# Graph attention on one core: ScalarE's copies of the value weight placed between the tiles of two other weights

## The chip, the cores and the metric

One core of a Trainium2 chip runs the kernel. The metric is the device time of one execution in microseconds (us). Engines are named TensorE (PE in the profile), VectorE (DVE), ScalarE (ACT), GpSimd (POOL) and SyncE (SP, which here only issues DMAs).

## The reference

`x` is (16, 512, 512), `adj` (512, 512) with zeros and ones, and the four weights are 512 by 512, all float32. For each of the 16 batches `h = x[b]`:

```
z_l = h @ W_lang.T
z_g = h @ W_grav.T
v   = h @ W_V.T
A_l = maximum(cosine(z_l, z_l), 0) without its diagonal
A_g = exp(-|z_g[n] - z_g[m]|^2 / (2 sigma^2)) without its diagonal
K_l, K_g = A * adj, each row divided by its sum
K   = w_l * K_l + (1 - w_l) * K_g          (w_l = sigmoid(gate_logit), sigma = exp(log_sigma))
out[b] = layernorm(h + (K @ v) @ W_O.T)
```

The kernel forms `W_V` times `W_O^T` once, as `wvo`, and `u = h @ wvo`, so that `K @ u` is the term that is added to `h`.

## The kernel before, in words

**Precision.** Every float32 matrix product is made of three passes over operands that are split in a high part (a copy rounded to fp32r, written by ScalarE) and a low part (the operand less its high part, written by VectorE, or by GpSimd for the value weight). `product_step` (lines 331 to 335) issues the passes high by high, high by low and low by high for one slice of 128 of the contraction; a product of 128 by 512 has four slices, so 12 matmuls.

**Tiling.** All matrices lie as four row tiles of 128 partitions by 512 elements. Eight PSUM banks of 128 by 512 are used as `g_bank` (4) and `ring` (4). Each product claims the next bank of the ring once the one before in it is evacuated (semaphore `evacuated`).

**Order of work.** There is no planner. Each engine has an order written out by hand, and semaphores between them. A prologue (lines 265 to 273, 374 to 430, 563 to 601, 768 to 800 and 1147 to 1161) loads and turns the weights and the first batch; then `all_batches` runs 14 batches of the `BATCH` list and a last piece for the last two (`LAST`).

The prologue, by engine:

- SP (lines 265 to 276) issues in this order: x of batch 0 in four pieces; W_lang into `ag`; W_V into `xb` (named `wv_nat`, semaphore `wv_loaded`); W_O in four block transfers of 128-byte pieces into `mask_r` (named `wo_blocks`); the two scalars; the adjacency into `mask`. Then it waits until the value weight's low parts are done (`wv_split`), and loads x of batch 1 in four transfers over `xb`. ScalarE issues the four pieces of W_grav at line 569.
- TensorE turns x, W_grav and W_lang with transposes into `g_bank` in the order of `START` (line 56): xT 0, wgT 0, xT 1, wgT 1, ..., wgT 3, then wlT 0 to 3. A tile's bank is free when VectorE has written its low part (`start_evacuated`). Between them it runs the steps of the first projection zg; the last step stands behind the four wlT tiles. Then come the products of `PROLOGUE` (line 58) without zg: zl 0 to 2, wvo 0 to 3, zl 3, u 0 to 3. Ahead of zl 0 it waits for the last wlT tile, ahead of wvo 0 for `wv_split` and `whole_split` at 4 (lines 422 and 423).
- ScalarE writes the high part of each `START` tile (line 584), then those of the products (`split_hi`, line 575). Behind zg 3 stand the value weight's four high parts (line 591) and, between them, those of the turned output weight (`whole_hi_part`, line 580); then the two exponentials of the scalars.
- VectorE writes the low parts of the `START` tiles (line 771) and of the products (`split_lo`, line 746), both from a PSUM bank and a high part in SBUF. Behind zg 3 it turns W_O out of `wo_blocks` into the two buffers of `whole` (`whole_transpose`, line 756) and subtracts the high part (`whole_lo_part`, line 760); both operands of line 760 lie in SBUF. The third and the fourth turn wait until a buffer of `whole` is free.
- GpSimd builds the identity, writes the value weight's low parts (line 1154, each behind `wv_hi`), and clears the mask's diagonal once the adjacency has landed (line 1158).

In the trace buffers bear the name of the memory: the value weight's parts are `u_odd_hi` and `u_odd_lo` (`wv` is `u[1]`), its source `xb`, the turned output weight `kT_hi` and `kT_lo` (`woT` is `kT`).

```
wg_nat, wl_nat, wo_blocks, wv_nat, wv, woT = al, ag, mask_r, xb, u[1], kT
...
pe.wait_ge(wv_split, T)
pe.wait_ge(whole_split, T)
```

Of the kernel before, what the change touches and what calls it, by code (L numbers as in the profile page):

```python
# [35 lines left out]
ACT = mybir.ActivationFunctionType  # L36
# [65 lines left out]
def graph_attention(nc, x, adj, w_lang, w_grav, w_v, w_o, gate_logit, log_sigma, out):  # L102
    B, N, D = x.shape
    T = N // P
# [14 lines left out]
    with ExitStack() as ctx:  # L119
# [3 lines left out]
        def sem(name):  # L123
            return ctx.enter_context(nc.semaphore(name))

        def hi_lo(name):
            return sb(name + "_hi", [P, T, D], F32R), sb(name + "_lo", [P, T, D], F32R)

        wgT, wlT, wvo = hi_lo("wgT"), hi_lo("wlT"), hi_lo("wvo")
# [35 lines left out]
        wg_nat, wl_nat, wo_blocks, wv_nat, wv, woT = al, ag, mask_r, xb, u[1], kT  # L165
# [11 lines left out]
        wl_loaded, wo_loaded, wv_loaded = sem("wl_loaded"), sem("wo_loaded"), sem("wv_loaded")  # L177
# [6 lines left out]
        wv_hi, wv_split = sem("wv_hi"), sem("wv_split")  # L184
# [378 lines left out]
        def _(act):  # L563
# [8 lines left out]
            def split_hi(bank, ready, pair, i):  # L572

                act.wait_ge(stream_ready, ready)
                nc.scalar.activation(pair[0][:, i, :], bank[:, :], ACT.Copy).then_inc(hi_written, 1)  # L575

            def whole_hi_part(b, k, pair):

                act.wait_ge(whole_transposed, b * T + (k + 1))
                nc.scalar.activation(pair[0][:, k, :], whole[:, k % 2, :], ACT.Copy).then_inc(whole_hi, 1)  # L580

            for n, (kind, k) in enumerate(START):
                act.wait_ge(start_ready, n + 1)
                nc.scalar.activation({"xT": xT, "wgT": wgT, "wlT": wlT}[kind][0][:, k, :], g_bank[n % T][:, :],
                                     ACT.Copy).then_inc(start_hi, 1)
            for n, (kind, i) in enumerate(PROLOGUE):
                split_hi(ring[n % RING], n + 1, {"zg": zg, "zl": zl, "wvo": wvo, "u": u[0]}[kind], i)
                if (kind, i) == ("zg", T - 1):
                    act.wait_ge(wv_loaded, 16)
                    for k in range(T):  # L590
                        nc.scalar.activation(wv[0][:, k, :], wv_nat[:, k, :], ACT.Copy).then_inc(wv_hi, 1)
                        if k:
                            whole_hi_part(0, k - 1, woT)
                    whole_hi_part(0, T - 1, woT)
                    act.wait_ge(scalars_loaded, 32)
                    nc.scalar.activation(gate_exp, gate_in, ACT.Exp, scale=-1.0).then_inc(scalar_exps, 1)
                    nc.scalar.activation(sigma, sig_in, ACT.Exp).then_inc(scalar_exps, 1)
# [144 lines left out]
        def _(dve):  # L742
# [62 lines left out]
            class Steps:  # L805
# [12 lines left out]
                def diagonals(self, db, rows_done, factor, col, done, row_tiles=range(T), turned=None):  # L818

                    for i in row_tiles:  # L820
                        dve.wait_ge(rows_done, self.rows(db, i))
                        nc.vector.scalar_tensor_tensor(
                            out=diag_out[:, i, :], in0=g_bank[i][:, i * P:(i + 1) * P], scalar=factor,
                            in1=ident[:, :], op0=ALU.mult, op1=ALU.mult, accum_out=col[:, i:i + 1])\
                            .then_inc(done, 1)
                        if turned is not None:
                            mine = [s for s, (a, _) in enumerate(OFF_BLOCKS) if a == i]
                            j0 = OFF_BLOCKS[mine[0]][1]
                            nc.vector.transpose(
                                off_wide.rearrange("p (d s i) -> p s d i", d=QN, i=Q)[:, mine[0]:mine[-1] + 1],  # L830
                                g_bank[i][:, j0 * P:(j0 + len(mine)) * P]).then_inc(turned, 1)
# [391 lines left out]
```

## Time and profile before

| what | us |
|---|---|
| median of 3 runs | 971.78 |
| lowest and highest of the 3 | 970.88, 973.36 |
| the profiled execution, its own time | 969.48 |
| its span, first to last instruction | 967.7 |
| busy: TensorE, VectorE, ScalarE, GpSimd | 956.3, 701.2, 323.4, 147.6 |
| mean granted TensorE clock | 1.000 of full speed |

The profile is of one execution. A start time is counted from the first instruction of the span; a row of the order of time has a start, a duration, an engine, a line of the kernel, the tile written and the tiles read. Where a row has xN, it is N instructions with one duration from the first's start to the last's end. TensorE's matmuls overlap, so that one row's duration is longer than its distance to the next.

### The profile page before, as it was taken

How to read it: one execution, taken by the hardware profiler on the slowest of the kernel's cores; microseconds unless marked ns; L12 is line 12 of the kernel's file. 1: busy time of each engine (PE TensorE's matmuls, PEld its weight loads, DVE VectorE, ACT ScalarE, POOL GpSimd, SP SyncE). 2: the span in 40 equal slices, each digit the busy share in tenths (PEclk: the TensorE clock that was granted, in tenths of full speed). 3: DMA queues.
4: the chain of work that ended last, by engine and by line, in shares of the span. 5: the costliest groups of instructions: out<-in, count | busy, mean ns of one | idle time of the engine just before them, and what ended most of it. 6: DMA issues, size and time to landing. Idle time of an engine off the chain costs nothing.

```text
span 967.7 us, 13226 instructions
## 1 busy us (share of the span) xinstructions
PE 956.3 (99%) x4802; PEld 827.4 (86%) x4802; DVE 701.2 (72%) x1954; ACT 323.4 (33%) x632; POOL 147.6 (15%) x155
## 2 busy tenths in 40 slices
PE   9999999999999999999999999999999999999997
PEld 7788888988889888888888889888888988889885
DVE  4557858777786777858777786777858767685588
ACT  4334243232432424243232432424243232432331
POOL 0302111021200212111021200212111021200231
PEclk9999999999999999999999999999999999999999
DMA  8322353442535434353442535434353442533001
GB/s 217 87 53 75 110 134 109 121 144 80 137 98 125 148 95 113 117 126 117 121 141 83 136 99 124 147 96 119 110 123 120 120 139 86 136 99 120 1 23 66
DMA packets 215872, 106.78 MB, mean 110 GB/s; under 512 B 140544, under 2 KB 187648, under 8 KB 215808
## 3 DMA queue, kind: packets, MB, share of 16 engines
q1 hardware_dynamic: 189504, 92.04, 34.0%
q10 hardware_dynamic: 26304, 13.90, 4.9%
q8 instruction: 38, 0.62, 0.3%
q14 instruction: 26, 0.21, 0.1%
HBM read 63.44 MB, written 42.47 MB: 109 GB/s over the span
## 4 chain that ended last, share of the span: by engine, by line
PE 92%; DVE 4%; DMA 2%; issue 0%; ACT 0%; ACTq 0%; POOLq 0%; POOL 0%; SPq 0%; DVEq 0%
PE ring L333 23%; PE ring L335 22%; PE ring L334 22%; PE g_bank L333 8%; PE g_bank L335 8%; PE g_bank L334 8%; DMA k_turned<-ag 1%; DMA off<-off_turned 1%; PE g_bank L328 1%; DVE kT_lo L760 1%; DVE al L927 1%; DMA off_turned<-off 0%; DVE al L904 0%; DMA y<-in_x_dram 0%; PE ring L473 0%
## 5 line engine op out<-in xcount | busy, mean ns | idle before, releaser
L746 DVE TENSOR_TENSOR zg_lo<-ring,zg_hi 128x512 fp32r<-128x512 f32 x64 | 43.9, 689 | 101.8 <-ACT zg_hi L575 101.8
L1179 POOL TENSOR_TENSOR rstd<-var_eps,neg_half 128x1 f32<-128x1 f32 x64 | 41.5, 649 | 417.1 <-DVE var_eps L973 417.1
L333 PE MATMUL ring<-xT_hi,wgT_hi 128*128 128x512 f32 x256 | 101.9, 398 | 0.0
L333 PE MATMUL ring<-xT_hi,wlT_hi 128*128 128x512 f32 x256 | 101.1, 395 | 0.0
L334 PE MATMUL ring<-xT_lo,wgT_hi 128*128 128x512 f32 x256 | 100.1, 391 | 0.0
L335 PE MATMUL ring<-xT_hi,wgT_lo 128*128 128x512 f32 x256 | 99.8, 390 | 0.0
L334 PE MATMUL ring<-xT_lo,wlT_hi 128*128 128x512 f32 x256 | 99.7, 389 | 0.0
L335 PE MATMUL ring<-xT_hi,wlT_lo 128*128 128x512 f32 x256 | 99.7, 389 | 0.0
L333 PE MATMUL ring<-wvo_hi,xT_hi 128*128 128x512 f32 x256 | 99.7, 389 | 0.0
L335 PE MATMUL ring<-wvo_hi,xT_lo 128*128 128x512 f32 x256 | 99.6, 389 | 0.0
L334 PE MATMUL ring<-wvo_lo,xT_hi 128*128 128x512 f32 x256 | 99.6, 389 | 0.0
L1172 POOL TENSOR_TENSOR mask_r<-mask,row 128x512 f32<-128x512 f32 x63 | 80.2, 1307 | 52.3 <-DVE row L840 52.3
L333 PE MATMUL g_bank<-zl_hi 128*128 128x384 f32 (+1 forms) x256 | 79.2, 310 | 0.6 <-DVE ag L849 0.6
L333 PE MATMUL g_bank<-zg_hi 128*128 128x384 f32 (+1 forms) x256 | 79.2, 309 | 0.0
L335 PE MATMUL g_bank<-zg_hi,zg_lo 128*128 128x384 f32 (+1 forms) x256 | 79.1, 309 | 0.0
L335 PE MATMUL g_bank<-zl_hi,zl_lo 128*128 128x384 f32 (+1 forms) x256 | 79.1, 309 | 0.0
L334 PE MATMUL g_bank<-zg_lo,zg_hi 128*128 128x384 f32 (+1 forms) x256 | 79.0, 309 | 0.0
L334 PE MATMUL g_bank<-zl_lo,zl_hi 128*128 128x384 f32 (+1 forms) x256 | 79.0, 309 | 0.0
L746 DVE TENSOR_TENSOR zl_lo<-ring,zl_hi 128x512 fp32r<-128x512 f32 x64 | 43.4, 679 | 33.0 <-ACT zl_hi L575 32.9
L1166 POOL TENSOR_TENSOR r<-nsq_max,neg_half 128x4 f32<-128x4 f32 x16 | 16.9, 1056 | 324.7 <-DVE nsq_max L881 324.7
L575 ACT ACTIVATE zl_hi<-ring 128x512 fp32r<-128x512 f32 x64 | 37.7, 593 | 79.5 <-PE ring L335 79.4
L575 ACT ACTIVATE zg_hi<-ring 128x512 fp32r<-128x512 f32 x64 | 38.2, 597 | 67.0 <-PE ring L335 65.2
(126 smaller groups left out, 2213.4 us busy)
## 6 DMA issues: line engine op xcount, KB each, us to landing
xb<-in_x_dram SPq DMA_DIRECT2D x60, 256.0 KB, 4.6
out_dram<-y SPq DMA_DIRECT2D x60, 256.0 KB, 2.0
k_turned<-ag SPq DMA_DIRECT2D x56, 256.0 KB, 2.5
y<-in_x_dram SPq DMA_DIRECT2D x14, 1024.0 KB, 7.2
off_turned<-off SPq DMA_DIRECT2D x28, 384.0 KB, 2.3
al<-k_turned SPq DMA_DIRECT2D x112, 64.0 KB, 2.2
al<-k_turned ACTq DMA_DIRECT2D x112, 64.0 KB, 2.6
off<-off_turned SPq DMA_DIRECT2D x56, 96.0 KB, 2.3
```

Source lines behind the costliest of these rows:

```text
L328: last = nc.tensor.transpose(bank[:, j * P:(j + 1) * P], blk, ident[:, :])
L333: nc.tensor.matmul(psum, lh, rh, start=k == 0, stop=False)
L334: nc.tensor.matmul(psum, lh, rl, start=False, stop=False)
L335: return nc.tensor.matmul(psum, ll, rh, start=False, stop=k == T - 1)
L575: nc.scalar.activation(pair[0][:, i, :], bank[:, :], ACT.Copy).then_inc(hi_written, 1)
L746: nc.vector.tensor_tensor(pair[1][:, i, :], bank[:, :], pair[0][:, i, :].bitcast(F32), ALU.subtract).then_inc(evacuated, 1)
L760: nc.vector.tensor_tensor(pair[1][:, k, :], whole[:, k % 2, :], pair[0][:, k, :].bitcast(F32), ALU.subtract).then_inc(whole_split, 1)
L927: nc.vector.scalar_tensor_tensor(out=al[:, i, :], in0=al[:, i, :], scalar=scale_l[:, i:i + 1], in1=ag[:, i, :], op0=ALU.mult, op1=ALU.add) ...
L1166: nc.gpsimd.tensor_tensor(r[:, :], nsq_max[:, :], neg_half[:, :], ALU.pow).then_inc(r_ready, 1)
L1172: nc.gpsimd.tensor_tensor(mask_r[:, i, :], mask[:, i, :], row[:, :], ALU.mult)\
L1179: nc.gpsimd.tensor_tensor(rstd[:, i:i + 1], var_eps[:, i:i + 1], neg_half[:, 0:1], ALU.pow)\
```

## The change

ScalarE's four copies of the value weight into its high parts, with the wait for W_V's load, move from behind the fourth zg tile to ahead of the first wlT tile, that is between the tiles of the gravity weight and those of the language weight. The output weight's high parts, which stood between them, now follow each other behind zg 3. No other engine's order is changed.

```
             for n, (kind, k) in enumerate(START):
+                if (kind, k) == ("wlT", 0):
+                    act.wait_ge(wv_loaded, 16)
+                    for row_tile in range(T):
+                        nc.scalar.activation(wv[0][:, row_tile, :], wv_nat[:, row_tile, :], ACT.Copy)\
+                            .then_inc(wv_hi, 1)
                 act.wait_ge(start_ready, n + 1)
...
                 if (kind, i) == ("zg", T - 1):
-                    act.wait_ge(wv_loaded, 16)
                     for k in range(T):
-                        nc.scalar.activation(wv[0][:, k, :], wv_nat[:, k, :], ACT.Copy).then_inc(wv_hi, 1)
-                        if k:
-                            whole_hi_part(0, k - 1, woT)
-                    whole_hi_part(0, T - 1, woT)
+                        whole_hi_part(0, k, woT)
                     act.wait_ge(scalars_loaded, 32)
```

## Rows read from the trace of the kernel before

**Rows 1.** The page: busy us by engine, and shares of the last chain.
```profile
PE 956.3 (99%) x4802; PEld 827.4 (86%) x4802; DVE 701.2 (72%) x1954; ACT 323.4 (33%) x632; POOL 147.6 (15%) x155
...
PE 92%; DVE 4%; DMA 2%; issue 0%; ACT 0%; ACTq 0%; POOLq 0%; POOL 0%; SPq 0%; DVEq 0%
```

**Rows 2.** TensorE's waits, whole span: us in total, times, longest.
```profile
PE ring L333 <- DVE kT_lo L760: 2.0, 1, 2.0
...
PE ring L333 <- DVE kT_lo L746: 1.0, 1, 1.0
```

**Rows 3.** TensorE in order of time: start us, us, engine, line, tile.
```profile
22.13 0.19 PEld L333 LDWEIGHTS ring<-xT_hi,wlT_hi 128*128 128x128 f32 x1 [0.18 <-DVE zg_lo L746]
...
29.95 0.39 PE L334 MATMUL ring<-xT_lo,wlT_hi 128*128 128x512 f32 x1
30.18 0.39 PE L335 MATMUL ring<-xT_hi,wlT_lo 128*128 128x512 f32 x1
32.59 0.47 PE L333 MATMUL ring<-kT_hi,u_odd_hi 128*128 128x512 f32 x1 [2.02 <-DVE kT_lo L760]
```

**Rows 4.** VectorE in order of time, 18.9 to 32.5; the same columns.
```profile
18.99 2.48 DVE L771 TENSOR_TENSOR wlT_lo<-g_bank,wlT_hi 128x512 fp32r<-128x512 f32 x4 [2.35 <-ACT wlT_hi L584]
...
23.79 1.29 DVE L756 STREAM_TRANSPOSE whole<-mask_r 128x512 f32<-128x512 f32 x2
25.18 1.53 DVE L760 TENSOR_TENSOR kT_lo<-whole,kT_hi 128x512 fp32r<-128x512 f32 x1
...
29.09 1.03 DVE L760 TENSOR_TENSOR kT_lo<-whole,kT_hi 128x512 fp32r<-128x512 f32 x1
30.05 2.40 DVE L760 TENSOR_TENSOR kT_lo<-whole,kT_hi 128x512 fp32r<-128x512 f32 x1
```

**Rows 5.** GpSimd in order of time, 23.5 to 32.
```profile
23.61 1.30 POOL L1154 TENSOR_TENSOR u_odd_lo<-xb,u_odd_hi 128x512 fp32r<-128x512 f32 x1 [22.05 <-ACT u_odd_hi L591]
24.87 1.30 POOL L1154 TENSOR_TENSOR u_odd_lo<-xb,u_odd_hi 128x512 fp32r<-128x512 f32 x1
...
27.84 1.74 POOL L1154 TENSOR_TENSOR u_odd_lo<-xb,u_odd_hi 128x512 fp32r<-128x512 f32 x1
29.53 2.37 POOL L1158 TENSOR_SCALAR_AFFINE_SELECT mask<-mask 128x2048 f32<-128x2048 f32 x1
```

**Rows 6.** ScalarE in order of time; [..] is idle time and releaser.
```profile
15.21 0.59 ACT L584 ACTIVATE wgT_hi<-g_bank 128x512 fp32r<-128x512 f32 x1
18.36 2.07 ACT L584 ACTIVATE wlT_hi<-g_bank 128x512 fp32r<-128x512 f32 x4 [2.56 <-PE g_bank L328]
...
22.90 1.14 ACT L591 ACTIVATE u_odd_hi<-xb 128x512 fp32r<-128x512 f32 x2
```

**Rows 7.** Loads of W_V and adjacency by tile, one of W_O.
```profile
L591 ACT ACTIVATE u_odd_hi<-xb x4: 614/619/623, 22.9 to 26.1; 128x512 fp32r<-128x512 f32 x4
L269 SPq DMA_DIRECT2D xb<-in_L_gnn_W_V_dram x1: 981/981/981, 3.6 to 3.6; - x1
DMA to landing us min/median/max: 3.3/4.6/12.2
...
DMA to landing us min/median/max: 6.8/6.8/6.8
...
mask_r<-in_L_gnn_W_O_dram SPq DMA_DIRECT2D x1, 256.0 KB, 12.6
```

**Rows 8.** By tile: ns min/median/max; then GpSimd near 86.
```profile
L760 DVE TENSOR_TENSOR xT_lo<-whole,xT_hi x60: 649/678/693, 58.6 to 868.5; 128x512 fp32r<-128x512 f32 x60
...
L904 DVE SCALAR_TENSOR_TENSOR al<-g_bank,mask_r x64: 673/686/692, 87.1 to 945.3; 128x512 f32<-128x512 f32 x64
...
84.83 5.07 POOL L1172 TENSOR_TENSOR mask_r<-mask,row 128x512 f32<-128x512 f32 x4 [3.24 <-DVE row L840]
```

**Rows 9.** SP's issues in order of time.
```profile
21.93 0.43 SPq L273 DMA_DIRECT2D mask<-in_adj_dram  x1
29.61 5.07 SPq L251 DMA_DIRECT2D xb<-in_x_dram  x4
```

## The prediction

> **What bounds the kernel now.** I began with the page: TensorE is busy for 956.3 of 967.7 us, and in the chain that ended last it has 92% [rows 1]. So only a stretch in which TensorE stands still can pay. In the list of TensorE's waits the longest is one of 2.0 us, for the low part of the turned output weight (tile kT_lo, line 760) [rows 2]. Its place is seen in TensorE's own order of time: the last matmul of the third language projection starts at 30.18, and the first of W_V·W_O^T not before 32.59 [rows 3]. Matmuls there follow one another every 0.23 us, so without a wait it would start at 30.18 + 0.23 = 30.41: the gap is worth 2.18 us, and that is the most this edit can give on this path.
>
> Why is kT_lo late? VectorE's order of time [rows 4] shows four subtractions of line 760 that take 1.53, 1.04, 1.03 and 2.40 us. The same line on the same shape, in batches where GpSimd is quiet, has a median of 678 ns (xT_lo) [rows 8]. GpSimd's order of time [rows 5] tells the rest: its four subtractions for the value weight's low part start at 23.61 and 24.87, a third follows, and the fourth lasts from 27.84 to 29.58; the clearing of the mask's diagonal follows from 29.53 to 31.90. VectorE's first subtraction starts at 25.18 and ends at 26.71, 0.54 us after GpSimd's second ends (26.17); its last starts at 30.05 and ends at 32.45, 0.55 us after the mask is cleared. GpSimd is held up too: 1.30 us for each of the first two tiles, 1.74 for the last. So the two engines take turns on whole instructions, and 6.00 us of line 760 stand where 4 x 0.68 = 2.72 would: 3.3 us lost to turns.
>
> The Trainium skill (SBUF — State Buffer, Who interferes with whom) has it as a lock: a VectorE instruction with two SBUF inputs and a GpSimd one that reads SBUF exclude each other for a whole instruction. By that rule the trace agrees, 2.40 us against 0.68.
>
> **The change, part by part.**
> (a) ScalarE's four copies into wv_hi move from after 22.90 to ahead of the first wlT copy. They need W_V landed: issued at 3.6, 12.2 us to landing (the largest of the loads into xb), so 15.8 [rows 7]. ScalarE ends its last wgT copy at 15.21 + 0.59 = 15.80 and then idles 2.56 us until 18.36, for TensorE's first wlT tile [rows 6]. Two of these copies in a row take 1.14 us, one 0.62, so each follows after 0.52. Four start at 15.80, 16.32, 16.84, 17.36, and the next instruction could start at 17.88, which is 0.48 us before it is wanted. Cost on the path: 0. The cover is that 2.56 us of idle time; if it is gone (W_V landing after 16.28), each us costs one, since behind the copies stand wlT_hi, then wlT_lo and zg_lo, back to back on VectorE from 18.99, and TensorE's weight load for the first zl (22.13) already waits 0.18 us for zg_lo [rows 3, 4]. ScalarE moves no DMA issue in this step; it is moved past eight copies of its own order.
> (b) GpSimd's four subtractions follow 0.09 us after the first copy ends (23.61 against 22.90 + 0.62) and 1.26 us apart: 16.51 to about 21.6 instead of 23.61 to 29.58. In that stretch VectorE runs lines 771 and 746, which read one operand from PSUM. What those cost beside GpSimd is shown in the batches: while GpSimd multiplies the mask's rows (84.83 to 89.90), VectorE's line 904 reads a bank of PSUM and a mask row in SBUF from 87.1 on, and all 64 of its instructions lie between 673 and 692 ns [rows 8]. Cost 0.
> (c) SP waits for those subtractions before it loads the next batch's x over xb: the first of these loads is issued at 29.61, 7.2 us after the adjacency's issue ends (21.93 + 0.43) [rows 9]. SP now goes on at 22.4. The four x loads (5.07 us of issue) then lie behind the 1 MB adjacency load in the same queue. Their price on the adjacency is not shown: its bound below is 0 (queue served in order), and above, if they mixed evenly, some 5 us later. I take 0, because the nearest rows show order: W_O's first transfer, issued right behind W_V's at 4.63, landed 12.6 us later, at 17.2, after W_V's 15.80 [rows 7]. A late mask would even help (rival 1), and x is first read ahead of u's third low part (line 774), far behind, so neither end costs anything.
> (d) W_O^T's chain on VectorE and ScalarE starts as before (23.79, after zg_lo). With 0.68 for line 760 and about 0.7 for a transpose, of which the next instruction waits for 0.65 (two in 1.29): subtraction 25.18 to 25.86 [rows 4], transpose to 26.6, subtraction 26.54 to 27.22, transpose 27.26 to 27.97, third subtraction 27.90 to 28.58. ScalarE's copy of the fourth tile takes 0.62, as on [rows 6, 7], 28.00 to 28.63; the fourth subtraction runs from 28.66 to 29.34. TensorE is free at 30.41: 1.07 us of slack, and the gap is closed. The value weight is ready since 21.6. zl_hi and zl_lo then come at 29 to 30, and wvo's second product, which needs their bank at about 33, doesn't see them.
> (e) Mask clearing: the adjacency lands at 21.93 + 6.8 = 28.73 [rows 7], before masked by GpSimd's own work until 29.53. Now it starts at 28.7 to 29.3, beside or just behind the fourth subtraction.
>
> Behind the gap nothing else changes: the batches run off TensorE, and all moves ahead together. What is late next is only the start and a wait of 1.0 us near the end [rows 2], which stays.
>
> **Sum.** -2.18 + 0 + 0 + 0 = -2.18 us. The profiled execution: span 967.70 - 2.18 = 965.52, with the 1.78 us around it 967.30 (before 969.48). The median of the runs is 971.78, 2.30 above the profiled execution; I subtract from it: 969.6 us.
>
> **Rivals.**
> 1. *The mask clearing slips in first* (970.4). The fourth subtraction starts at 28.66, the adjacency lands at 28.73: 0.07 us decide. If GpSimd is first, its instruction holds VectorE for 1.78 us (31.90 minus 30.12, the end of VectorE's third), to 28.66 + 1.8 = 30.5, and then 0.55: 31.05. The matmul follows 0.14 us later (32.59 after 32.45), at 31.2: gain 1.4, time 970.4. For it: the distance; against it: x's loads can only delay the mask.
> The Trainium skill (SBUF — State Buffer, Practical consequences) says that issue order decides who blocks. By that rule the time here is 970.4 if GpSimd is first; with shared speed the full gain would stay in either order. The row with 2.40 us speaks for blocking.
> 2. *W_V lands late*. The trace shows one landing in one execution, 0.48 us inside its bound. From 16.28 on, the copies push wlT; at 17.3 the gain is 1.2 (970.6), at 18.5 it is nil. Against: nothing that the change touches is issued ahead of W_V.
> 3. *Slower: GpSimd also takes turns with subtractions that read PSUM.* Then VectorE's run from 18.99 meets the last two and a half of GpSimd's subtractions: 0.1 + 2 x 1.26 = 2.6 us. There is no slack at zl's first weight load, so TensorE's three zl end at 30.41 + 2.6 = 33.0 against 32.59: 0.4 us slower, 972.2. It decides from the second such turn on. [Rows 8] speak against it, over 64 instructions.
> 4. *The gain is given back*: the change closes the gap but a later wait grows by as much (971.8), or the copies wait so that nothing moves. For it: DMAs fall differently after the shift; against it, the largest wait behind the gap is 1.0 us [rows 2].
>
> **How the numbers follow.** Forecast 50%, rival 1 25%, rival 2 10%, rival 3 5%, rival 4 10%. 0.3% is 2.9 us, about what a measurement of this kernel can tell from no change; the largest possible gain is below it, so "same" is likeliest. The three runs before spread over 2.5 us (970.88 to 973.36), so a median after may fall 0.7 us under the forecast, below 968.86: 0.15 for faster. Slower by over 2.9 us needs rivals 2 or 3 at several times their price: 0.03. Range: from 2.18 gained and 1.2 of scatter (968.4) up to no gain (971.9).
>
> **What would show it.** Right: the four wv_hi copies start at about 15.8, the first wlT_hi still at 18.4; line 1154 four times 1.30 us, done by 21.7; line 760 at 0.65 to 0.7 us for the first three; TensorE's 2.0 us wait gone, W_V·W_O^T starting at 30.4, and the span shorter by just that. Rival 1: a fourth kT_lo of about 2.4 us and a wait of 0.8. Rival 2: ScalarE idle before the copies, released by a DMA, and wlT_hi after 18.4. Rival 3: lines 771 and 746 at 1.3 us or more. Wrong altogether: the wait gone and the span unchanged, or a span over 967.7.

## The result, and the profile after

| | median us | runs | lowest, highest |
|---|---|---|---|
| before | 971.95 | 12 | 969.26, 973.52 |
| after | 968.48 | 12 | 966.69, 971.30 |

The ratio is 0.9963 (95% interval 0.9954 to 0.9973): 3.5 us faster, where 2.2 were forecast. The interval, 2.6 to 4.5 us, leaves the forecast out. Together with two more comparisons below (new_again, new_third) there are 22 runs of the changed kernel with a mean of 968.49 us, and the five later comparisons hold 120 runs of the kernel before with a mean of 971.78: 3.3 us faster, give or take 0.5.

The profiled execution seems to say the opposite. It took 971.30 us, with a span of 969.6 us, the longest of the twelve, and longer than the profiled execution before (969.48). The page of the changed kernel, busy time and the last chain [rows 1]:

```profile
PE 956.4 (99%) x4802; PEld 827.4 (85%) x4802; DVE 699.6 (72%) x1954; ACT 323.6 (33%) x632; POOL 146.3 (15%) x155
...
PE 90%; DVE 5%; DMA 3%; issue 1%; ACT 0%; POOL 0%; ACTq 0%; POOLq 0%; SPq 0%; DVEq 0%
```

TensorE is as busy as before to 0.1 us, so the 1.9 us that this span is longer are waits. TensorE's waits in the changed kernel [rows 2]:

```profile
PE g_bank L333 <- DVE ag L850: 4.2, 3, 1.6
PE g_bank L378 <- POOL ident L1151: 1.6, 1, 1.6
PE ring L333 <- DVE kT_lo L747: 1.0, 1, 1.0
PE ring L333 <- DVE kT_lo L761: 0.4, 1, 0.4
```

The 2.0 us ahead of W_V W_O^T have become 0.4. But three waits of 4.2 us in sum for `ag` (line 850) stand where the profile before has two of 0.6 us. They lie in the batches, far from the change. First the prologue, engine by engine. ScalarE and GpSimd in order of time [rows 6, 5]:

```profile
15.34 0.59 ACT L589 ACTIVATE wgT_hi<-g_bank 128x512 fp32r<-128x512 f32 x1
15.82 2.19 ACT L586 ACTIVATE u_odd_hi<-xb 128x512 fp32r<-128x512 f32 x4
18.46 2.07 ACT L589 ACTIVATE wlT_hi<-g_bank 128x512 fp32r<-128x512 f32 x4 [0.45 <-PE g_bank L328]
```

```profile
16.54 5.04 POOL L1155 TENSOR_TENSOR u_odd_lo<-xb,u_odd_hi 128x512 fp32r<-128x512 f32 x4 [14.97 <-ACT u_odd_hi L586]
28.53 1.92 POOL L1159 TENSOR_SCALAR_AFFINE_SELECT mask<-mask 128x2048 f32<-128x2048 f32 x1 [6.95 <-DMA mask<-in_adj_dram]
```

The copies start at 15.82 and take 2.19 us; the first wlT copy is at 18.46 and still waits for TensorE, 0.45 us of cover left. GpSimd's four take 5.04 us in place of 5.97. VectorE [rows 4]:

```profile
19.09 2.48 DVE L772 TENSOR_TENSOR wlT_lo<-g_bank,wlT_hi 128x512 fp32r<-128x512 f32 x4 [2.33 <-ACT wlT_hi L589]
...
23.88 1.30 DVE L757 STREAM_TRANSPOSE whole<-mask_r 128x512 f32<-128x512 f32 x2
25.29 0.69 DVE L761 TENSOR_TENSOR kT_lo<-whole,kT_hi 128x512 fp32r<-128x512 f32 x1
...
26.65 0.65 DVE L761 TENSOR_TENSOR kT_lo<-whole,kT_hi 128x512 fp32r<-128x512 f32 x1
...
28.75 2.24 DVE L761 TENSOR_TENSOR kT_lo<-whole,kT_hi 128x512 fp32r<-128x512 f32 x1
```

Line 772, beside GpSimd from 19.09 on, keeps its 0.62 us a tile. Line 761 (760 before) takes 0.69 and 0.65, but the fourth 2.24 us: it starts at 28.75, and GpSimd's mask clearing at 28.53. So this execution is rival 1. TensorE [rows 3]:

```profile
30.32 0.39 PE L335 MATMUL ring<-xT_hi,wlT_lo 128*128 128x512 f32 x1
31.14 0.47 PE L333 MATMUL ring<-kT_hi,u_odd_hi 128*128 128x512 f32 x1 [0.43 <-DVE kT_lo L761]
```

The first product comes at 31.14 in place of 32.59. SP's issues, then the landings of the adjacency and of the loads into xb up to 60 us, which are W_V (12.1) and the four x loads, in us (min/median/max) [rows 9, 7]:

```profile
21.21 0.43 SPq L273 DMA_DIRECT2D mask<-in_adj_dram  x1
21.68 9.46 SPq L251 DMA_DIRECT2D xb<-in_x_dram  x4
```

```profile
L273 SPq DMA_DIRECT2D mask<-in_adj_dram x1: 434/434/434, 21.2 to 21.2; - x1
...
DMA to landing us min/median/max: 7.3/7.3/7.3
...
DMA to landing us min/median/max: 4.6/8.0/12.1
```

The adjacency takes 7.3 us in place of 6.8 with x's load behind it, but was issued 0.7 us earlier, and lands at 28.5.

### The profile page after: what moved, and what is told of

Same layout as the page of the kernel before. It is cut to its first block, busy times and chain, and to the rows that moved or that the text cites. A ratio compares the mean times of both kernels' runs of the same rounds, so it can differ in the third digit from the quotient of the medians.

```text
span 969.6 us, 13226 instructions
## 1 busy us (share of the span) xinstructions
PE 956.4 (99%) x4802; PEld 827.4 (85%) x4802; DVE 699.6 (72%) x1954; ACT 323.6 (33%) x632; POOL 146.3 (15%) x155
## 4 chain that ended last, share of the span: by engine, by line
PE 90%; DVE 5%; DMA 3%; issue 1%; ACT 0%; POOL 0%; ACTq 0%; POOLq 0%; SPq 0%; DVEq 0%
PE ring L333 22%; PE ring L334 22%; PE ring L335 22%; PE g_bank L333 8%; PE g_bank L335 8%; PE g_bank L334 8%; DMA off<-off_turned 1%; DMA off_turned<-off 1%; DMA k_turned<-ag 1%; PE g_bank L328 1%; DVE al L928 1%; DVE al L905 0%; DVE bn L966 0%; DVE kT_lo L761 0%; DMA y<-in_x_dram 0%
```

## The experiments

A kernel named old_ is the one before with the edit shown, new_ the changed one. Each was compared with 15 to 35 runs of the kernel before on its chip (the first comparison with 12); their medians lie between 971.41 and 971.95, so kernels of different comparisons are to be compared by their ratios. "First product" is the start of TensorE's first matmul of W_V W_O^T in the profile, "long periods" what the batches 4, 7 and 11 take in the profile beyond the 57.97 us of the others, in sum (from one inverse norm on GpSimd to the next). In new_nine, new_nine_x_late and old_long_filled batch 10 takes 0.5 to 0.6 us more as well, which the column leaves out. "Low clocks" counts runs whose mean granted TensorE clock over the span is 0.997 or below; the clock also falls at the very end, when TensorE is done, by an amount that varies, so it is a rough sign: the means are given to 0.001, and kernels without a gap have 0.998 to 1.000.

| kernel | median us | ratio to before (95%) | first product | long periods | low clocks |
|---|---|---|---|---|---|
| before | 971.95 | | 32.59 | 1.6 | 46 of 120 |
| after | 968.48 | 0.9963 (0.9954 to 0.9973) | 31.14 | 5.0 | 0 of 12 |
| old_again | 971.84 | 1.0006 (0.9995 to 1.0016) | 32.59 | 4.1 | 5 of 12 |
| new_again | 969.15 | 0.9969 (0.9956 to 0.9981) | 30.30 | 3.8 | 0 of 5 |
| new_third | 968.11 | 0.9953 (0.9940 to 0.9966) | 30.33 | 2.5 | 0 of 5 |
| new_clear_late | 968.27 | 0.9965 (0.9953 to 0.9978) | 29.93 | 3.2 | 0 of 5 |
| old_clear_late | 969.43 | 0.9978 (0.9968 to 0.9989) | 30.58 | 2.3 | 0 of 7 |
| new_lo_held | 970.38 | 0.9988 (0.9979 to 0.9997) | 32.12 | 2.0 | 0 of 11 |
| old_filled | 968.43 | 0.9972 (0.9962 to 0.9982) | 32.36 | 0.0 | 0 of 8 |
| new_gap | 970.85 | 0.9995 (0.9985 to 1.0005) | 33.00 | 1.4 | 6 of 12 |
| new_pe_delay | 968.67 | 0.9975 (0.9966 to 0.9984) | 32.69 | 1.5 | 0 of 11 |
| old_nine | 973.03 | 1.0021 (1.0010 to 1.0032) | 36.30 | 0.1 | 3 of 12 |
| new_nine | 971.30 | 0.9991 (0.9982 to 1.0001) | 34.72 | 1.3 | 0 of 11 |
| new_nine_clear | 970.88 | 0.9987 (0.9977 to 0.9996) | 33.88 | 0.9 | 0 of 11 |
| new_nine_x_late | 970.49 | 0.9992 (0.9984 to 1.0000) | 34.61 | 1.6 | 0 of 12 |
| old_mid | 970.76 | 0.9985 (0.9976 to 0.9994) | 32.31 | 0.0 | 3 of 11 |
| new_mid | 967.01 | 0.9949 (0.9936 to 0.9961) | 31.13 | 0.0 | 0 of 5 |
| new_mid_clear | 967.19 | 0.9948 (0.9935 to 0.9960) | 30.08 | 0.0 | 0 of 5 |
| old_gap_long | 973.42 | 1.0020 (1.0011 to 1.0028) | 34.73 | 0.7 | 9 of 11 |
| old_long_filled | 971.46 | 0.9990 (0.9980 to 0.9999) | 34.78 | 0.0 | 0 of 12 |

### Who blocks kT_lo

The changed kernel again, unedited:

> The changed kernel once more. Theory P (the gain is the prologue's alone): in this profile the fourth kT_lo waits behind the mask clearing, TensorE waits 0.4 us ahead of W_V W_O^T, the first product starts at 31.1, and the ratio to the kernel before is that of 1.4 to 2.2 us, 0.9977 to 0.9985. Theory S (the 12 runs' 3.3 us is real, the batches' waits for the turned blocks got shorter too): ratio about 0.9965, and the three long batch periods (batches 4, 7 and 11) add less than the 4.9 us of the changed kernel's first profile.

VectorE, GpSimd and TensorE in order of time:

```profile
27.72 1.47 DVE L761 TENSOR_TENSOR kT_lo<-whole,kT_hi 128x512 fp32r<-128x512 f32 x2
...
28.89 2.08 POOL L1159 TENSOR_SCALAR_AFFINE_SELECT mask<-mask 128x2048 f32<-128x2048 f32 x1 [7.40 <-DMA mask<-in_adj_dram]
...
30.30 0.39 PE L333 MATMUL ring<-kT_hi,u_odd_hi 128*128 128x512 f32 x1
```

Here the clearing starts at 28.89, behind the start of the fourth subtraction; the third and the fourth take 1.47 us together, and TensorE doesn't wait: the forecast case, and not the blocked one that theory P expected of this run. The ratio, 0.9969, is nearer to theory S. Of three profiles of the changed kernel two have the first product at 30.3 and one at 31.1.

new_clear_late and old_clear_late have one line more on GpSimd:

```
             pool.wait_ge(adj_loaded, 16)
+            pool.wait_ge(whole_split, T)
```

> The mask clearing waits until W_O^T's four low parts are done. Both theories: all four kT_lo take 0.65 to 0.7 us, the fourth ends at 29.3, TensorE's wait is gone and the first product starts at 30.5, 0.6 us ahead of the changed kernel's first profile. Time: 0.6 us less than new_again by P. By S the rest of the gain is the same as in new_again.

> The kernel before with the mask clearing behind W_O^T's low parts; ScalarE's copies stay where they were. Turn theory: the fourth kT_lo, at 30.05, takes 0.65 us in place of 2.40, ends at 30.7, and TensorE waits 0.4 us in place of 2.0; first product at 30.85, gain 1.75 us, ratio 0.9982. If instead what delays kT_lo is ScalarE's order of copies, the fourth kT_lo starts no earlier but the first product moves by less than 0.5 us.

In new_clear_late all four subtractions are short and the first product starts at 29.93. Its mean is 0.3 us below that of new_again, which five runs of each can't tell from nothing (give or take 1.0). VectorE and TensorE in old_clear_late:

```profile
29.75 0.68 DVE L760 TENSOR_TENSOR kT_lo<-whole,kT_hi 128x512 fp32r<-128x512 f32 x1
...
30.58 0.47 PE L333 MATMUL ring<-kT_hi,u_odd_hi 128*128 128x512 f32 x1 [0.31 <-DVE kT_lo L760]
```

The fourth subtraction takes 0.68 us and not 2.40, and TensorE's wait is 0.31 us. The median is 2.0 us below the kernel before, without any of ScalarE's copies moved: the whole instruction that VectorE waited for was most of the gap.

new_lo_held is the changed kernel with this on GpSimd, in the loop of line 1153:

```
                 pool.wait_ge(wv_hi, k + 1)
+                pool.wait_ge(hi_written, T)
```

> The changed kernel, but GpSimd's four subtractions are held until ScalarE has written the four zg high parts, so that they lie where they were (from about 23.1). Turn theory: kT_lo takes 1.0 to 1.5 us again for the first three, the mask clearing follows at about 29, and TensorE waits 1.5 to 2.1 us: the gain falls to 0.5 us or less, ratio 0.9995 to 1.000. If the early copies themselves were what helps, the gap stays closed and the ratio is that of new_again.

VectorE, GpSimd and TensorE:

```profile
28.62 3.35 DVE L761 TENSOR_TENSOR kT_lo<-whole,kT_hi 128x512 fp32r<-128x512 f32 x2
...
23.15 5.95 POOL L1156 TENSOR_TENSOR u_odd_lo<-xb,u_odd_hi 128x512 fp32r<-128x512 f32 x4 [21.59 <-ACT zg_hi L575]
29.06 2.37 POOL L1160 TENSOR_SCALAR_AFFINE_SELECT mask<-mask 128x2048 f32<-128x2048 f32 x1
...
32.12 0.47 PE L333 MATMUL ring<-kT_hi,u_odd_hi 128*128 128x512 f32 x1 [1.53 <-DVE kT_lo L761]
```

ScalarE's copies are early as in the changed kernel, but GpSimd's subtractions lie where they were, and the gap is back: the wait is 1.53 us. The early copies alone bring little. The gain left, 1.0 us in the median, is 0.5 us of a first product at 32.12 (GpSimd starts at 23.15 in place of 23.61), and a rest that goes with the clock below: none of its 11 runs is low.

### The gain is more than the gap

old_again is the kernel before, unedited. old_filled is the kernel before with work that is thrown away in the gap, and new_gap and new_pe_delay are the changed kernel with a gap or with work there:

```
                 elif (kind, i) == ("wvo", 0):
+                    for _ in range(9):
+                        nc.tensor.matmul(bank[:, :], wlT[0][:, 0, 0:P], xT[0][:, 0, :], start=True, stop=True)
```

This is old_filled. new_gap:

```
                 elif (kind, i) == ("wvo", 0):
+                    pe.wait_ge(evacuated, 7)
```

new_pe_delay, behind the waits:

```
+                if (kind, i) == ("wvo", 0):
+                    for _ in range(6):
+                        nc.tensor.matmul(bank[:, :], wv[0][:, 0, 0:P], woT[0][:, 0, :], start=True, stop=True)
```

> The kernel before once more, for a second profile. Its first profile was a short execution (969.5 us where its median is 971.4 to 972.0). Theory P (gain in the prologue alone): the wait ahead of W_V W_O^T is 2.0 us again, and what this execution has more than the first lies in the batches' long periods (together 1.6 us there), which then vary by chance. Theory G (the gap itself is larger in usual executions): first product after 33.0.

> The kernel before, with nine more matmuls of 128x512 (2.0 us, their sums thrown away) in the gap ahead of W_V W_O^T, so that TensorE doesn't stand still there. If the gap costs just its time: same as before within 0.1% (first product at 32.5 to 32.8). If standing still costs more than its time (a clock that falls): 1 us faster or more.

> The changed kernel, with TensorE held ahead of W_V W_O^T until the third zl is evacuated: a gap of 2.2 to 2.6 us is put back, with first product at 32.6 to 33.2, while all other engines' work lies as in the changed kernel. Theory P: the ratio to the kernel before is 1.000. Theory S (the rest of the gain comes from where the other work lies, x's load or GpSimd's): 0.9985 to 0.999.

> The changed kernel with six more matmuls (1.36 us, thrown away) ahead of W_V W_O^T. They first fill what was left of the gap (0 to 0.8 us). Theory P: 0.6 to 1.4 us slower than the changed kernel, ratio to the kernel before 0.9980. Theory S with a shift in time as its cause: the batches' long periods change too, and the time changes by more or less than the delay.

old_again: the same first product (32.59), and 2.5 us more in the long periods; that is the whole difference of the two profiled executions of this kernel (969.48 and 971.86). So the profile I predicted from was a lucky one, in its batches.

old_filled is 3.0 us faster with the first product only 0.2 us earlier. By what was expected of it, that speaks for a gap that costs more than its time. But its long periods are gone too, so it can't tell the clock from the batches. The long periods of batches 4 and 11 are waits for the store of the turned blocks (line 282). The store's row in the changed kernel, near 295 us, and the landings there of this store and the loads behind it; then the same of old_filled:

```profile
L282 SPq DMA_DIRECT2D off_turned<-off x1: 326/326/326, 295.5 to 295.5; - x1
...
DMA to landing us min/median/max: 2.2/2.6/4.8
```

```profile
L282 SPq DMA_DIRECT2D off_turned<-off x1: 326/326/326, 296.7 to 296.7; - x1
...
DMA to landing us min/median/max: 2.2/2.5/2.7
```

The longest landing, the store's, is 4.8 us in one and 2.7 at most in the other. Batch 7 of the changed kernel has another cause of the same kind: its store is issued at 471.19 and the loads behind it already at 473.51, but one of these loads (line 224) lands only after 4.8 us. The single transfers in the trace, around the slow store of the changed kernel, which was issued at 295.48 (start us, queue, bytes, ns):

```
297.612 q8 16384B 959ns
298.555 q1 3072B 335ns
298.875 q1 3072B 280ns
299.152 q1 3072B 125ns
...
299.861 q1 4B 9ns
```

The other 120 pieces of 3072 bytes had started by 297.3; the last eight start one behind the other, the first of them as a 16 KB transfer of the queue q8, which the page calls "instruction", ends. In the twenty profiles 14 stores take over 2 us from their first piece to their last, and each of them has such a transfer 0.2 to 1.4 us after its first piece. Four other stores have one in the same place and take 1.0 us, so the meeting alone doesn't decide; that the late pieces share a DMA engine with it is inferred. old_filled has 18 TensorE instructions more (nine matmuls and their weight loads) ahead of the batches, and its fetches lie elsewhere. That q8 carries TensorE's program is inferred from this.

new_gap came back to 0.9995, new_pe_delay stayed at 0.9975 although it holds TensorE for 1.36 us. Neither can be read alone, since both may move the fetches (their long periods are 1.4 and 1.5).

### The same fetches on both sides

Nine tiny matmuls behind the warm-up in the nine-kernels (new_nine_clear with the wait of new_clear_late, new_nine_x_late with `sp.wait_ge(whole_split, T)` ahead of x's load), and behind the prologue's last product in the mid-kernels:

```
                 nc.tensor.transpose(g_bank[0][:, 0:P], ident[:, :], ident[:, :])
+            for _ in range(9):
+                nc.tensor.matmul(g_bank[0][:, 0:4], ident[:, :], ident[:, 0:4], start=True, stop=True)
...
                     project(bank, kind, i)
+            for _ in range(9):
+                nc.tensor.matmul(g_bank[0][:, 0:4], wvo[0][:, 0, 0:P], wlT[0][:, 0, 0:4], start=True, stop=True)
```

> The kernel before with nine tiny matmuls (4 columns, thrown away) behind the warm-up: TensorE's program is 18 instructions longer ahead of the batches, and does next to nothing more. Fetch theory (the long batch periods come from fetches of TensorE's program that fall on the store of the turned blocks; old_filled was fast because it moved them): the first product stays at 32.6 to 33.0, the three long periods add under 0.5 us, and the time is 3 us or so below the kernel before, 968.5. Clock or gap theory (old_filled was fast because TensorE didn't stand still): no gain, 971.5.

> The same nine tiny matmuls in the changed kernel. With the long periods gone in both, the difference to old_nine is the prologue's gain alone and the scatter is small. Theory P: 1.5 to 2.3 us below old_nine, about 966.5. Theory S (the change also shortens the batches in another way): 3 us below.

> As new_nine, with the mask clearing behind W_O^T's low parts: TensorE's gap closed in every execution. 0 to 0.6 us below new_nine, 2.2 us below old_nine, and 5 us below the kernel before: the fastest of all.

> As new_nine, with SP holding x's load of the next batch until W_O^T's low parts are done, about where it was. If x's load beside the adjacency costs or brings nothing: same as new_nine within 0.5 us, and the adjacency lands at the same time. If the load delays the adjacency: the mask clearing starts earlier than in new_nine, and the fourth kT_lo is blocked more often.

The float32 ones behind the warm-up were not free: TensorE issued 18 for 9, with 18 weight loads, so that its program is 36 instructions longer and not 18 as expected. They took 3.8 us, and the prologue is 3.7 us later. The time lost there hides the fetches' gain, so the absolute times miss what I expected. The long periods are gone from old_nine's profile all the same (0.1 us), but not from the other three (0.9 to 1.6 us), so these pairs don't have the same fetches in effect. new_nine is 2.3 us below old_nine in the mean, give or take 0.9. With the clearing held (new_nine_clear) it is 0.4 us less, give or take 0.7. With x's load late (new_nine_x_late) the mask clearing starts at 28.55 in place of 28.65, and the mean differs by 0.2 us, give or take 0.6: no effect of x's load is seen.

> The kernel before, with nine tiny fp32r matmuls (4 columns, thrown away) behind the last product of the prologue. TensorE's program is 18 instructions longer ahead of the batches, as in old_filled, and the prologue is untouched. Fetch theory: the three long periods add under 0.5 us in the profile, the first product of W_V W_O^T stays at 32.6, and the mean time is 1.5 to 3 us below the kernel before although TensorE's 2.0 us wait stands.

> The same nine in the changed kernel. Theory P: 1.5 to 2.2 us below old_mid, which is the prologue's share of the change; what the change gained beyond it (about 1 us) is then chance or the fetches. Theory S: 3 us below old_mid.

> As new_mid with the mask clearing behind W_O^T's low parts. 0.3 us below new_mid in the mean (0 to 0.8 by execution) and over 4 us below the kernel before: the fastest.

> The changed kernel a third time, beside the same runs of the kernel before. Theory P: 2.0 us below it; theory S: 3.3 us below it. The profile shows one of the two cases at the mask clearing (first product at 30.3 or 31.1) and long periods that add 1.5 to 5 us.

All three mid-kernels have no long periods in their profiles. old_mid is 1.4 us below the kernel before in the mean (1.5 to 3 were expected), and new_mid_clear is level with new_mid. new_third is 4.1 us below the kernel before in the mean, give or take 1.1. new_mid is 3.2 us below old_mid in the mean, give or take 0.8: theory S, it seemed, with the same fetches in both. (Part of it is a wait in batch 0, where a transfer of q8 meets the reload of the blocks: 0.8 us in the profile of old_mid, 0.5 in new_mid_clear, none in new_mid.) The profile of old_mid shows what it is. TensorE in order of time:

```profile
32.31 0.47 PE L333 MATMUL ring<-kT_hi,u_odd_hi 128*128 128x512 f32 x1 [1.99 <-DVE kT_lo L762]
32.62 0.42 PE L334 MATMUL ring<-kT_lo,u_odd_hi 128*128 128x512 f32 x1
32.85 0.62 PE L335 MATMUL ring<-kT_hi,u_odd_lo 128*128 128x512 f32 x1
33.26 0.63 PE L333 MATMUL ring<-kT_hi,u_odd_hi 128*128 128x512 f32 x1
...
35.82 0.60 PE L333 MATMUL ring<-kT_hi,u_odd_hi 128*128 128x512 f32 x1
36.25 0.41 PE L334 MATMUL ring<-kT_lo,u_odd_hi 128*128 128x512 f32 x1
36.50 0.40 PE L335 MATMUL ring<-kT_hi,u_odd_lo 128*128 128x512 f32 x1
```

From 32.85 to 36.25 eight matmuls start 0.43 us apart, where the usual distance is 0.23. In windows (the granted clock is the number ahead of the last two):

```profile
24.00:32.00 8.00, 6.33 (x28) 4.89 (x27) 7.83 (x8) 5.11 (x11) 7.62 (x5) 1.00 0.54 161
32.00:36.30 4.30, 3.99 (x11) 3.19 (x12) 2.47 (x9) 0.00 (x0) 0.00 (x0) 0.60 1.15 181
36.30:50.00 13.70, 13.70 (x62) 11.34 (x61) 3.46 (x5) 2.99 (x5) 0.00 (x0) 1.00 0.02 3
```

The clock was 1.00 until 32.0, while TensorE stood still, and is 0.60 in the mean of the stretch behind: by the matmuls' distance it is at its lower level, 1.2 GHz, from 32.85 on, half a microsecond after TensorE has resumed, and at 2.4 GHz again from 36.3 on. The eight take 3.40 us in place of 8 x 0.23 = 1.8: the clock costs 1.6 us on top of the gap. Neither profile of the unedited kernel before has it, and new_mid, with 0.6 us of waiting, hasn't.

### The clock by itself

old_gap_long is the kernel before with TensorE held longer in the same place; old_long_filled fills that time:

```
                 elif (kind, i) == ("wvo", 0):
+                    for _ in range(18):
+                        nc.tensor.matmul(bank[:, :], wlT[0][:, 0, 0:P], xT[0][:, 0, :], start=True, stop=True)
+                    pe.wait_ge(evacuated, 7)
```

old_gap_long has the wait alone.

> The kernel before with TensorE also held until the third zl is evacuated: it stands still for 4.4 us or so ahead of W_V W_O^T in place of 2.0. Clock theory (the rest of the gain is the granted clock, which in some executions of the kernel before falls to half for 3.4 us behind the gap and costs 1.6 us, as in the profile of old_mid): nearly every execution now pays, so the time is 2.2 us (the longer gap) and about 1 us more above the kernel before, matmuls behind the gap come every 0.43 us in the profile, and the mean clock is 0.997 or below in most runs. If the gap costs just its time: 2.2 us, and clocks as before.

> The same hold, with 18 matmuls of 128x512 (4.1 us, thrown away) in it. The first product starts where it does in old_gap_long, but TensorE doesn't stand still. Clock theory: no matmul at 0.43 us behind it, clocks of 0.998 and above, and 1.6 us or more faster than old_gap_long (the fetches of TensorE's program also lie otherwise, which may add or take 2 us).

Windows of old_gap_long, then of old_long_filled:

```profile
30.00:34.70 4.70, 0.38 (x2) 0.00 (x1) 4.56 (x9) 1.29 (x3) 1.71 (x1) 0.85 0.94 148
34.70:40.00 5.30, 5.27 (x13) 4.14 (x14) 0.00 (x0) 0.00 (x0) 0.00 (x0) 0.50 0.43 67
```

```profile
30.00:34.70 4.70, 4.58 (x21) 3.46 (x19) 4.63 (x10) 1.38 (x3) 1.81 (x1) 1.00 0.94 148
34.70:40.00 5.30, 5.22 (x23) 4.34 (x24) 0.72 (x2) 0.60 (x1) 0.00 (x0) 1.00 0.42 66
```

The first product is at 34.7 in both. In old_gap_long the clock falls within the gap (0.85 in its mean) and is 0.50 for 5.3 us behind it, 13 matmuls where the other has 23, and 9 of its 11 runs have a low mean clock, none of the other's 12. The median is 2.0 us apart. That old_gap_long is 1.6 us above the kernel before, and not the 3 expected, goes with long periods of 0.7 in its profile; its added wait may have moved the fetches, which isn't shown.

## Why the prediction was right or wrong

The step that failed is in the first paragraph: "the gap is worth 2.18 us, and that is the most this edit can give on this path". The gap's own time was right. What it missed, and what "behind the gap nothing else changes" put at nothing, is what the gap does to the matmuls behind it: in some executions the granted clock falls to half after TensorE has stood still, which costs another 1.6 us. The profile before showed a clock of 1.00 there, and I took one execution for all. The runs bear it out. Of 120 runs of the kernel before, 46 have a mean clock of 0.997 or below, and they are 1.3 us longer (972.60 against 971.27, give or take 0.3). Where the gap is about 1.5 us or less, or filled, none of 120 runs has, those of the changed kernel (22) among them; new_gap, with the gap put back, has 6 of 12. The count is only a sign, and likely too low: the profiled execution of old_mid, which has the fall, has a mean clock of 0.998 and isn't in it.

The sum as measured: the first product comes at 30.30, 30.33 or 31.14 in place of 32.59, 2.0 us in the mean; the clock, 46/120 x 1.6, is 0.6 us. The mean clocks give a second estimate: 0.9979 over the 120 runs of the kernel before and 0.9988 over the 120 without the gap. The fall in old_mid (half the clock from 32.85 to 36.25, of a span of 969.5) takes 0.0018 from the mean, so the difference of 0.0010 stands for such a fall in some 55% of the executions, 0.9 us. That makes 2.6 to 2.9 of 3.3 (give or take 0.5). The other 0.4 to 0.7 us is not settled. It may be scatter, since the long periods alone vary between 1.6 and 5.0 us in profiles of kernels with the same TensorE program. new_gap, 0.6 us in the median below the kernel before in its comparison in spite of a first product 0.4 us later, hints at something more. So does old_clear_late: its gap is closed to 0.31 us and no run is low, yet it is 1.0 us above new_again and new_clear_late in the mean (give or take 0.8), whose first products come only 0.3 and 0.7 us earlier.

The measured median, 968.48, lies 0.1 us inside the range forecast (968.4). That is owed to the 1.2 us of scatter put into the range, and not to a term of the sum.

By its steps:
- (a) right: copies at 15.82, first wlT copy 0.1 us later than before, with 0.45 us of cover (0.48 forecast). Rival 2 didn't appear.
- (b) right: GpSimd's subtractions at 16.54 to 21.6, VectorE's PSUM reads undisturbed. Rival 3 falls with the row of 19.09.
- (c) right in effect: the adjacency took 0.5 us longer, where nothing was taken. The first two x loads take 8.0 and 9.0 us to landing (3.3 and 4.6 before), the other two 4.6 and 5.0 as before, and nobody waits for them.
- (d) right: the four subtractions start about 0.1 us after the times given. In the first profile the fourth then lasts 2.24 us, which is rival 1.
- (e) rival 1 was real, at its own price: a first product at 31.14 against the 31.2 worked out, in one of the three profiles of the changed kernel. old_clear_late shows the same from the other side, 2.0 us for keeping one instruction of GpSimd out of the way. The Trainium skill (SBUF — State Buffer, Who interferes with whom) has it that issue order decides who blocks. The traces agree: the clearing starts at 28.53 and the fourth subtraction at 28.75 in the first profile, at 28.89 and about 28.5 in new_again.
- Rival 4 is refuted: nothing was given back. But "only DMA timing" was a fair worry: the long periods vary more than the effect.
- The chances: 0.82 on "within 0.3%" was too sure. It rested on a largest possible gain of 2.18 us; with the clock's 0.6 to 0.9 us in the sum the forecast would have been 2.6 to 3.1 us, on both sides of the bound of 2.9.

The Trainium skill (TensorE: Matmul & The Clock Gate, Why this matters for your kernels) warns that TensorE's clock drops back after long idle gaps between bursts of matmuls, and the gaps it warns of are longer than this one. In these runs the gap of 2.0 us was enough in about four to six executions of ten, at a price of 1.6 us, and the measurement decides. The gap of 4.4 us, which the warning does cover, lowered the clock in at least 9 of 11.

## What to carry to other kernels

Price a gap of TensorE of 2 us and more at more than its length: count the matmuls behind it at the lower clock, by the share of executions that have it, and look at the mean clock of all runs, not only of the profiled one. When a VectorE instruction with both inputs in SBUF is late, look for the GpSimd instruction that ends 0.6 us before it does; a wait on GpSimd's side (old_clear_late, one line) brought 2.0 us here without moving any work. And before two profiles are compared, compare the waits that the edit can't have touched: here the long periods differ by 3.4 us and hide the gain.

The fastest kernels are new_mid and new_mid_clear, 0.9949 and 0.9948 of the kernel before. In the same comparison the changed kernel had 0.9953 (0.9940 to 0.9966), so a gain over it isn't shown.

## What the runs showed of the hardware that I had not expected

- In all 14 stores of 384 KB that were slow, a 16 KB transfer of the instruction queue had started 0.2 to 1.4 us after the first piece; in one of them, shown above, the landing went from 2.3 to 4.8 us as the last eight pieces started one behind the other. This costs the batch up to 2.0 us. Where the transfers fall moves with the length of TensorE's program: 18 more instructions ahead of the batches cleared all three long periods in the profiles of four kernels (old_filled and the mid-kernels), 36 more cleared them in old_nine and left 0.9 to 1.6 us in the three with the change.
- The granted clock falls after a gap of 2.0 us in some executions only: a quarter (3 of 12 in old_nine) to a half (6 of 12 in new_gap) of the runs by kernel and comparison have low clocks, and 9 of 11 with a gap of 4.4 us.
- Nine float32 matmuls of 4 columns count as 18 and take 3.8 us (old_nine, from 3.8 us on); nine in fp32r take 1.06 us (new_mid, at 55.7 us, granted clock 1.00). The stretches differ, so the ratio isn't one of the types alone.
